# Dense stream of a graph kernel started in the first gather stage and spread over six stages, with four row buffers per gather stage

### What does this kernel compute?

```python
# N = 100000 nodes, E = 25000 edges sorted by dst, F = 128 features, all f32
h = relu(layernorm(x)); x = x + elu(gat0(h, edges))                    # edge softmax, sum by dst
h = relu(layernorm(x)); x = x + gat1(h, edges, edge_attr)              # edge softmax, sum by dst
h = relu(layernorm(x)); x = x + layernorm2(relational_sum(h) + h)      # 8 edge types; gamma, beta
h = relu(layernorm(x))
x = x + relu(layernorm3(gat3(h, edges + self loops).mean(heads) + bias)) + h
```

### What was edited?

The dense stream gets its own counter of ticks. A table says how many each stage runs: 22 in gather 0, 30 in sum 0, 34 in gather 1, 36 in sum 1, 36 in gather 2, 42 in relations and 5 to drain; the ticks of a stage are spread evenly over its 49 chunks. In gather 0 the first 22 tiles of the table copy are the dense stream's own: X is loaded from x, c0 is added, the stream goes on with it and the same tile is stored to T2; the other 174 tiles are copied through four buffers XC. In sum 0 the stream also loads from x and adds c0. Two additions of each tick are on VectorE in gather 0 and on GpSimd elsewhere. Gather 1 now has ScalarE scale U, as sum 1, gather 2 and relations had. X has five buffers instead of four; each gather stage has four buffers for the rows gathered by src instead of two, and gather 0 four for those by dst. A few index tiles are merged, and the gathers from T2 and the scatter into it use an element offset.

```diff
+NX = 5
...
-    X = [sb(f"X{i}", [P, G, F + 1], F32) for i in range(4)]
...
+    X = [sb(f"X{i}", [P, G, F + 1], F32) for i in range(NX)]
...
+    SPREAD = {"a0": 22, "c0": 30, "a1": 34, "c1": 36, "a2": 36, "r": 42}
+    FIRST, END = -1, NDC + LAG + 2
+    BEGIN, _t = {}, FIRST
+    for _ph in ("a0", "c0", "a1", "c1", "a2", "r"):
+        BEGIN[_ph] = _t
+        _t += SPREAD[_ph]
+    def ticks(ph, c):
+        if ph not in SPREAD:
+            return []
+        if c == NCH:
+            return list(range(BEGIN["r"] + SPREAD["r"], END))
+        n = SPREAD[ph]
+        return list(range(BEGIN[ph] + c * n // NCH, BEGIN[ph] + (c + 1) * n // NCH))
+    def stage_of(t):
+        return [ph for ph in BEGIN if BEGIN[ph] <= t][-1]
+    BY_ACT = {t: stage_of(t) not in ("a0", "c0") for t in range(FIRST, END)}
+    SHARED = {t: stage_of(t) in ("c1", "r") for t in range(FIRST, END)}
+    ADDS = {t: "dve" if stage_of(t) == "a0" else "pool" for t in range(FIRST, END)}
+    FROM_X = len([d for d in range(NDC) if stage_of(max(d - 2, FIRST)) in ("a0", "c0")])
+    COPIED = len([d for d in range(NDC) if stage_of(d - 1) == "a0"])
+    def at(t, lag):
+        d = t - lag
+        return 0 <= d < NDC, d, d % 4, d // 4
+    def count(mode, lag, t):
+        return sum(1 for u in range(FIRST, t + 1) if mode[u] and at(u, lag)[0])
+    d_ld = [lasting(f"dense_x_loaded{i}") for i in range(NX)]
...
+        ok, d, s, q = at(t, 3)
         if ok:
-            sync_wait(sp, d_x3, d + 1)
...
-        first = isinstance(k, int) and 4 * k + NCH * ph + j == 0
-        for lag in ((0, -1) if first else (-1,)):
-            ok, d, s, q = at(ph, j, lag, k)
+            sp.wait_ge(d_x3, d + 1)
+            sp.dma_start(T3[d * CH + EP:(d + 1) * CH + EP, :].rearrange("(p g) f -> p g f", g=G),
+                         X3[s][:, :, :]).then_inc(d_x3st[s], 16)
+        for lag in ((-1, -2) if t == FIRST else (-2,)):
+            ok, d, s, q = at(t, lag)
             if ok:
-                sync_wait(sp, d_x3, d - 3)
-                sp.dma_start(X[s][:, :, :].rearrange("p g f -> p (g f)"),
-                             T2[bass.ds(d * CH + EP, CH), :].rearrange("(p g) f -> p (g f)", g=G)).then_inc(d_ld[s], 16)
...
+                at_least(sp, d_x3, d - NX + 1)
+                if d < FROM_X:
+                    if 0 <= d - NX < COPIED:
+                        sp.wait_ge(d_x1st[d % NX], (d // NX) * 16)
+                    sp.dma_start(X[d % NX][:, :, 0:F],
+                                 x[d * CH:(d + 1) * CH, :].rearrange("(p g) f -> p g f", g=G)).then_inc(d_ld[d % NX], 16)
+                else:
+                    sp.dma_start(X[d % NX][:, :, :].rearrange("p g f -> p (g f)"),
+                                 T2[EP + d * CH:EP + (d + 1) * CH, :].rearrange("(p g) f -> p (g f)", g=G)).then_inc(d_ld[d % NX], 16)
...
+    def dense_copy(sp, t):
+        ok, d, s, q = at(t, -1)
+        if ok:
+            sp.wait_ge(d_x1, d + 1)
+            sp.dma_start(T2[EP + d * CH:EP + (d + 1) * CH, :].rearrange("(p g) f -> p (g f)", g=G),
+                         X[d % NX][:, :, :].rearrange("p g f -> p (g f)")).then_inc(d_x1st[d % NX], 16)
...
+        okn, dn, sn, qn = at(t, -1)
+        if okn and dn < FROM_X:
+            xn = X[dn % NX][:, :, 0:F]
+            dve.wait_ge(d_ld[dn % NX], (dn // NX) * 16 + 16)
+            dve.tensor_tensor(xn, xn, wide(c0b[:, :]), ALU.add).then_inc(d_x1, 1)
+        if ADDS[t] == "dve":
+            dense_adds(dve, t)
+    def dense_adds(eng, t):
+        ok1, d1, s1, q1 = at(t, 1)
+        ok5, d5, s5, q5 = at(t, 5)
         if ok1:
-            pool.wait_ge(d_u, d1 + 1)
-            x = X[s1][:, :, 0:F]
-            pool.tensor_tensor(x, x, be2b[:, :].unsqueeze(1).broadcast_to([P, G, F]), ALU.add).then_inc(d_xb, 1)
+            eng.wait_ge(d_u, d1 + 1)
+            x1 = X[d1 % NX][:, :, 0:F]
+            eng.tensor_tensor(x1, x1, wide(be2b[:, :]), ALU.add).then_inc(d_xb, 1)
         if ok5:
-            pool.wait_ge(d_x3st[s5], q5 * 16 + 16)
-            pool.wait_ge(d_u3, d5 + 1)
+            eng.wait_ge(d_x3st[s5], q5 * 16 + 16)
+            eng.wait_ge(d_u3, d5 + 1)
             x3 = X3[s5][:, :, :]
...
+        NB = 4
         SW = F + 1 if l in (1, 2) else F
-        SR = [take(G * SW).rearrange("p (g f) -> p g f", f=SW) for _ in range(2)]
-        DR = [take(G * SW).rearrange("p (g f) -> p g f", f=SW) for _ in range(2)]
+        SR = [take(G * SW).rearrange("p (g f) -> p g f", f=SW) for _ in range(NB)]
+        DR = [take(G * SW).rearrange("p (g f) -> p g f", f=SW) for _ in range(NB if l == 0 else 2)]
         XTS, XTD = take(CH), take(CH)
         UDT = [take(CH) for _ in range(2)]
...
+        if l == 0:
+            XC = [take(G * (F + 1)).rearrange("p (g f) -> p g f", f=F + 1) for _ in range(4)]
+        assert a[0] <= ACOLS, (l, a[0])
...
+        copies = list(range(COPIED, NDC)) if l == 0 else []
+        def copied(c):
+            return range(c * len(copies) // NCH, (c + 1) * len(copies) // NCH)
+        def times(c, n):
+            return 16 * (c // NB + 1) * n
+        def d_times(c, n):
+            return 16 * (c // ND + 1) * n
         with nc.Block() as block:
             @block.gpsimd
             def _(pool):
-                def body(k, j):
-                    b, q = half(j, k)
-                    c = k * 4 + j
-                    at_least(pool, s_tr, c - 1)
-                    at_least(pool, s_st, c - 1)
+                for c in range(NCH):
+                    b = c % NB
+                    at_least(pool, s_tr, c - NB + 1)
+                    at_least(pool, s_st, c - NB + 1)
                     if l == 0:
-                        at_least(pool, d_tr, c - 1)
-                        at_least(pool, d_st, c - 1)
-                        at_least(pool, st_d0[b], q * 16)
+                        at_least(pool, d_tr, c - NB + 1)
+                        at_least(pool, d_st, c - NB + 1)
+                        at_least(pool, st_d0[b], times(c, 1) - 16)
...
+                def store_first(c):
+                    sp.wait_ge(d_ldr[c % NB], times(c, 4))
+                    sp.dma_start(D0[c * CH:(c + 1) * CH, :].rearrange("(g p) f -> p g f", p=P), DR[c % NB]).then_inc(st_d0[c % NB], 16)
+                def copy_load(i):
+                    if i < len(copies):
+                        d = copies[i]
+                        rows = min(CH, N - d * CH)
+                        at_least(sp, xc_st[i % 4], (i // 4) * 16)
+                        sp.dma_start(XC[i % 4][0:rows // G, :, 0:F],
+                                     x[d * CH:d * CH + rows, :].rearrange("(p g) f -> p g f", g=G)).then_inc(xc_ld[i % 4], 16)
+                def copy_store(i):
+                    d = copies[i]
+                    sp.wait_ge(xc, i + 1)
+                    sp.dma_start(T2[EP + d * CH:EP + (d + 1) * CH, :].rearrange("(p g) f -> p (g f)", g=G),
+                                 XC[i % 4].rearrange("p g f -> p (g f)")).then_inc(xc_st[i % 4], 16)
...
+                for c in range(NCH):
+                    for n in ((0, 1) if c == 0 else (c + 1,)):
+                        if n < NCH and l:
+                            d_load(n)
+                        if n < NCH and l == 1:
+                            e_load(n)
+                    if l == 0 and c == 0:
+                        for i in range(3):
+                            copy_load(i)
+                    for t in ticks(ph, c):
+                        dense_sp(sp, t)
+                    for i in copied(c):
+                        copy_store(i)
+                        copy_load(i + 3)
+                    if l == 0 and c >= 1:
+                        store_first(c - 1)
+                        for t in ticks(ph, c - 1):
+                            dense_copy(sp, t)
+                    if l == 3 and c >= 1:
+                        store_side(c - 1)
+                    if logits and c >= 2:
+                        store_logits(c - 2)
+                if l == 0:
+                    store_first(NCH - 1)
+                    for t in ticks(ph, NCH - 1):
+                        dense_copy(sp, t)
+                    for i in range(4):
+                        sp.wait_ge(xc_st[i], 16 * len(range(i, len(copies), 4)))
+                    for i in range(NX):
+                        at_least(sp, d_x1st[i], 16 * len(range(i, COPIED, NX)))
                 if l == 3:
-                    store_side(0, NCH // U)
+                    store_side(NCH - 1)
                 if logits:
-                    store(-1, NCH // U)
-                    store(0, NCH // U)
-                n0, n1 = (NCH + 1) // 2, NCH // 2
+                    store_logits(NCH - 2)
...
-                    if l == 0:
-                        for i in range(4):
-                            dve.wait_ge(x_ld[i], c * 16 + 16)
-                            dve.tensor_tensor(X[i][:, :, 0:F], X[i][:, :, 0:F],
```

(140 more changed lines are left out.)

423 lines of the change are left out of this document (182 added, 241 removed).

### What did one profiled run look like?

One profiled execution on the slowest core, in us unless ns is written; L12 is line 12 of the kernel. 1 busy time (PEld: TensorE's weight loads), 2 busy tenths in 40 slices (PEclk: granted clock), 3 DMA queues, 4 the chain that ended last, 5 costly groups with the idle time before them and its releaser, 6 DMA issues. The chain is left out here.

```text
span 4074.3 us, 48161 instructions
## 1 busy us (share of the span) xinstructions
PE 2843.5 (70%) x8712; PEld 1346.9 (33%) x8712; DVE 3092.8 (76%) x11838; ACT 2272.0 (56%) x6945; POOL 2532.5 (62%) x2318
## 2 busy tenths in 40 slices
PE   1656561553798983666677776888888599469997
PEld 1222220211343431333344443444444333134443
DVE  3444435665699996999999998999999633479997
ACT  0222220211687871999888885777777655223333
POOL 1777760666555650666677774777777577247786
PEclk7888885555899996889777777999999799789998
DMA  2999982876444542777644453555555255379997
GB/s 77 270 270 278 276 258 97 193 186 162 130 136 131 146 133 76 211 214 214 200 143 145 148 149 107 164 162 159 156 163 164 89 161 160 104 242 324 330 322 228
DMA packets 742417, 741.12 MB, mean 182 GB/s; under 512 B 98065, under 2 KB 530610, under 8 KB 742116
## 3 DMA queue, kind: packets, MB, share of 16 engines
q1 hardware_dynamic: 698212, 650.88, 53.3%
q0 software_dynamic: 43904, 87.17, 8.9%
HBM read 486.78 MB, written 254.11 MB: 182 GB/s over the span
## 5 line engine op out<-in xcount | busy, mean ns | idle before, releaser
L712 PE MATMUL Q<-WW,U3T 128*128 128x256 f32 x1568 | 490.9, 467 | 0.0
L778 POOL DMA_INDIRECT ARENA<-T,IDX x392 | 391.2, 998 | 125.7 <-issue 106.0
L609 POOL TENSOR_TENSOR X<-X,be2b 128x512 f32<-128x512 f32 x196 | 235.2, 1200 | 297.9 <-ACT UU L679 211.1
L712 PEld LDWEIGHTS Q<-WW,U3T 128*128 128x128 f32 x1568 | 341.7, 229 | 152.4 <-issue 100.6
L892 DVE TENSOR_TENSOR X<-X,c0b 128x512 f32<-128x512 f32 x196 | 136.1, 695 | 304.3 <-DMA X<-in_x_dram 302.7
L646 ACT ACTIVATE U<-X,SMnm,SMr 128x128 f32<-128x128 f32 x784 | 321.1, 482 | 63.2 <-DVE SMnm L534 63.2
L1544 POOL DMA_INDIRECT T<-ARENA,ENDN x196 | 197.9, 1010 | 217.8 <-DVE ARENA L1486 163.6
L987 PE MATMUL BK<-ARENA,CC 128*128 128x512 f32 x392 | 243.2, 705 | 78.4 <-ACT ARENA L927 78.4
L906 DVE BATCH_NORM_STATS2 STS<-ARENA 128x6 f32<-128x128 f32 x784 | 169.3, 278 | 167.5 <-DMA ARENA<-T,IDX 167.5
L1717 PE MATMUL BK<-ARENA,W2T 128*128 128x512 f32 x392 | 223.9, 678 | 102.0 <-DVE ARENA L1835 102.0
L778 POOL DMA_INDIRECT ARENA<-in_x_dram,SRC x196 | 203.8, 1040 | 145.0 <-POOLq L98 77.4
(11 more groups left out here) (268 smaller groups left out, 7979.3 us busy)
## 6 DMA issues: line engine op xcount, KB each, us to landing
ARENA<-AL SPq DMA_DIRECT2D x296, 256.0 KB
T<-X SPq DMA_DIRECT2D x196, 258.0 KB, 3.7
ARENA<-T SPq DMA_DIRECT2D x196, 258.0 KB, 3.3
X<-T SPq DMA_DIRECT2D x196, 258.0 KB, 3.9
T<-X SPq DMA_DIRECT2D x196, 256.0 KB, 3.4
X<-in_x_dram SPq DMA_DIRECT2D x195, 256.0 KB, 5.9
out_dram<-O SPq DMA_DIRECT2D x195, 256.0 KB, 3.1
T<-ARENA SPq DMA_DIRECT2D x98, 258.0 KB
```

The lines of the kernel that those rows point to most:

```text
L609: pool.tensor_tensor(x, x, be2b[:, :].unsqueeze(1).broadcast_to([P, G, F]), ALU.add).then_inc(d_xb, 1)
L712: last = te.matmul(Q[:, g, :], U3T[s5 % 2][:, g * P:(g + 1) * P], WW3[:, :], start=False, stop=g % 2 == 1)
L778: pool.indirect_dma_start(out=SR[b][:, g, :], out_offset=None, in_=source, in_offset=bass.IndirectOffsetOnAxis(ap=index[:, c * G + g:c * G ...
```

### How long did it take before?

| | |
|---|---|
| median of 3 runs | 4067.49 us (4047.59 to 4070.12) |
| profiled execution | 4076.11 us, span 4074.3 us |
| VectorE busy | 3092.8 us (76%) |
| TensorE matmul busy | 2843.5 us (70%) |
| GpSimd busy | 2532.5 us (62%) |
| ScalarE busy | 2272.0 us (56%) |
| DMA | 741.12 MB, mean 182 GB/s |

### What did the forecast say?

Bounds were taken by stage: VectorE in several, DMA in the first gather, TensorE in layer-1 gather. Minus 290 us in later stages and plus 251 in the first two gave minus 39: 4030 us, range 3940 to 4115.

### What happened to the run time?

The edit cost 1.0% of the run time.

| | before | after |
|---|---|---|
| median | 4065.06 us (4047.59 to 4070.12, 4 runs) | 4111.2 us (4097.81 to 4113.72, 4 runs) |
| ratio after to before | | 1.0104, 95% interval 1.0082 to 1.0127 |
| profiled execution, span | 4074.3 us | 4096.0 us |
| VectorE busy | 3092.8 us | 3171.8 us |

What follows compares the result with a forecast made beforehand.

Steps and rivals of the forecast that it cites:

- first gather stage: Gather stage with the table copy: 22 chunks with a tick need some 15 us, 27 take 10; about 600 us, plus 68.
- small difference of large terms: Whole kernel: minus 290 us in the later stages against plus 251 in the first two, net minus 39.
- gather stage of layer 1: With 34 ticks: VectorE 305 us, TensorE 420 at a clock of 0.94, ScalarE 390; taken as 440, minus 83.
- sum stage of layer 1: VectorE busy 392 of 397 us; 13 ticks fewer at 5.2 us each give 62 us back.
- gather stage of layer 2: Fewer ticks in this gather stage: about 370 us, minus 81.
- the first sum stage at 495 us: 30 chunks of 13.2 us and 19 of about 5 that wait less for landed scatters: about 495 us, plus 183.
- VectorE's work of a tick in that stage: First sum stage: a tick brings VectorE 9.0 us on top of 3.7 us a chunk.
- four passes of one multiply-add: VectorE's work of a tick: four passes of L594 at 657 ns, 2.6 us of the tick.
- The strongest way to the other side: In-order queues tie copy, gathers and ticks: first gather stage 680 us, layer-1 gather only 480, about 4150 us in all.
- The rewrite without the new spread: Rival set for the run without ticks in the first two stages: the rewrite itself costs, over 4085 us; no chance given.
- The ticks in the first gather stage: Rival set for the run without them: they hold up the copy and cause the slowdown; 4065 us or less; no chance given.
- The table changes: Rival set for the Relu run: main cost of ticks in the first sum stage, 77 us or more; no chance given.

### Why was the prediction wrong?

**The main cause.** The change puts 30 ticks of the dense stream into the first sum stage, where one costs 7.7 us, while a tick less in a later stage gives back 4 to 5. With these 30 ticks put into the four later stages the kernel took 4003.6 us, against 4111.2 with them and 4065.1 before the change: they cost 108 us net, more than the whole slowdown. (When the first gather stage has no tick, the same 30 cost 61 us: 4120.1 against 4059.2.) From first to last scan the stage takes 510.9 us with 30 ticks and 281.0 with none, hence 7.7 us each. VectorE bounds it with the ticks, busy 460 of 537 us; without them it is busy 183 of 305. The 30 ticks raise its busy time by about 276 us, and its idle time without them was 122.

**Forecast: 39 us faster, 4030 us.** Measured 46 us slower, 4111.2. The time lies in the range of 3940 to 4115, but the sign was wrong. The prediction called the net a small difference of large terms, and rightly: the two stages that pay, forecast at plus 251, took 49 us more than that, and the later ones, forecast at minus 290, gave back 10 less. Term by term, forecast and then measured in the profiled executions, whose spans differ by 22 us of the 46:

| stage | forecast | measured |
|---|---|---|
| first gather stage | +68 | +78 |
| first sum stage | +183 | +222 |
| gather stage of layer 1 | -83 | -103 |
| sum stage of layer 1 | -62 | -64 |
| gather stage of layer 2 | -81 | -62 |
| relations stage | -56 | -49 |
| gather stage of layer 3 | -8 | -2 |

**The step that failed: the first sum stage at 495 us.** It was reckoned as 30 chunks with a tick at 13.2 us and 19 without at about 5, "that wait less for landed scatters". The first price was right: from the end of VectorE's work of one chunk to the end of the next, the 30 took 13.1 us on average. The second was not: the chunks without a tick took 6.7, some 30 us more in all. Their wait for scatters did go, 96 us of it. But VectorE's subtract-and-min took 1.88 us on average in these chunks instead of 0.49, because GpSimd's two additions of the tick in front held it up in 17 of the 19. VectorE also waits there 1.4 us for the elu's Exp, which ScalarE runs behind the tick's own work and two table loads of 1.28 us. Over the stage that wait grew from 12.5 us to 53. The step also left out the end of the stage: from the last scan to the next stage's first gather it takes 27 us (25 before), and the old 312 us hold that too. These two make up most of the distance from 495 to the measured 537.7 us.

**A right sum from a wrong reason.** VectorE's work of a tick in that stage was taken as 9.0 us; its busy time grew by (460 - 184) / 30 = 9.2. But the prediction put 2.6 us of a tick on four passes of one multiply-add at a mean of 657 ns. Its median in the kernel before was 347 ns, and single ones took up to 2676 ns while GpSimd ran its additions beside them. In the first sum stage all of these passes took about 348 ns, so the term should have been 1.4. The lost time came back on other instructions that GpSimd's additions met there, much of it in the chunks without a tick. With the additions moved to VectorE, 41 us more work for it, its busy time stayed at 460 us, its wait for the Exp fell from 53 to 13 us, and the kernel took 4075.7 us instead of 4111.2. The chunks without a tick went from 6.7 to 4.2 us, those with one from 13.1 to 13.6. So contention between the two engines is a second cause, worth about 36 us, inside the first. The Trainium skill, "GPSIMD Engine Reference", section Specifications, says that GpSimd shares its SBUF interfaces with VectorE and contends with VectorE's instructions that run in a 2-port mode or read two SBUF inputs. The trace agrees for the second kind, where a scalar_tensor_tensor on two tiles took 0.82 us instead of 0.14. A tensor_scalar with one tile input took 2.04 us instead of 0.49; that fits the first kind, though the rows do not show its mode.

**The first gather stage: right size, wrong make-up.** The forecast blamed VectorE's ticks, which hold up the table copy, for all of plus 68. With no tick in it the rewritten stage still took 660 us against 628, so 32 us come from the rewritten copy and gather loop and 45 from 22 ticks: 2.1 us each, the cheapest place of all, where VectorE was busy only 213 of 531 us before. Why the new loop is slower is open: its DMA share is 0.86 to 0.88 against 0.95. With two row buffers instead of four the stage took 947 us, but held up by another wait, for the stores of gathered rows, so that run doesn't show whether gathers that run further ahead crowd out the copy.

**The later stages: right in direction, off by up to 20 us.** The layer-1 gather stage gained 103 us and not 83. With 50 ticks and the rest of the rewrite it already takes 33 us less than with 49 before; with two row buffers instead of four it takes 35 us more, so the buffers are worth about that. Between 50 and 34 ticks a tick is worth (577.0 - 507.2) / 16 = 4.4 us. TensorE (400 us busy of 432) and ScalarE (381) were the busiest there at the end, as forecast. The layer-1 sum stage came out at minus 64 against minus 62, but 13 ticks at the prediction's 5.2 us would be 68; measured they gave 4.9 each. The layer-2 gather stage gained 62 and not 81: (493.0 - 428.6) / 14 = 4.6 us a tick, where 81 us for 13 ticks would be 6.2. Even the 62 may flatter it: two other kernels with the same ticks there took 435 and 436 us, not 429.

**The strongest way to the other side** was told as trouble in the first gather stage (680 us) and a small gain in the layer-1 one. Both did better than that; the loss came from the first sum stage, for which no such doubt was given.

**Rivals that fell.** The rewrite without the new spread: 4059.2 us, ratio to before 0.9987 (0.9973 to 1.0001), so it isn't the cause. The ticks in the first gather stage: without them the kernel took 4120.1, so they don't make it slower; whether they help is within the spread of the runs, while with no ticks in the first sum stage they gain 56 us (4059.2 to 4003.6). The table changes: with Relu in place of the Exp of that stage 60 loads of 1283 ns went, 77 us of ScalarE's time, and the kernel got 23 us faster (4088.0). The Trainium skill, "ScalarE: Activation LUTs", section What ACT_TABLE_LOAD costs, puts a load at about 1283 ns, as here. It adds a drain of about 1380 ns to each change, an estimate of 160 us for 60. The trace does not agree with that: ScalarE was idle 0.02 us in front of a load, and the Exp started 0.02 us behind it.

### What carries over to other kernels?

Spreading a background stream over more stages pays only where the price of a step in the new stage is below what it gives back in the old one; both are slopes (time of the stage against steps in it), and one run with the steps of a single stage taken away measures them. A stage whose engine is idle 40% of the time has room for that much work and no more: 122 us were free in the first sum stage, 276 us of busy time came on top, and a tick cost 7.7 us there, against 2.1 in the stage that waited for DMA. The steps also lengthen the chunks between them that hold none. Here a mean well above its median was a collision with another engine and not the price of the instruction, and it did not travel with the instruction to another stage.

### What did the runs show of the hardware that was not expected?

- GpSimd's elementwise additions hold up VectorE: a tensor_scalar of 128x512 took 2.04 us instead of 0.49 and ended 0.3 us after the second of two additions, in 17 of 17 cases. It had started during the first and did not get its turn between the two.
- 60 such additions stretched VectorE's work by as much as doing them itself would have (41 us). Done on the busy engine they filled its wait for ScalarE, and the kernel was 36 us faster.
- Taking out 77 us of ScalarE work moved these collisions to other instructions: the mean of one fell from 1026 to 486 ns, and that of another rose from 400 to 1136 ns. An experiment that shifts the phase of two engines changes more than its one cost.
- In a stage that stores the gathered rows of a chunk one chunk later, two row buffers instead of four made 706 us into 947.
